# Two-layer attention and expert kernel: turned scores and scores for the maxima coupled across the halves of the array

## The edit

The loops that issued the two scores and then the two turned tiles become one loop. It issues the turned tile of rows 0-63, the score of rows 64-127, the turned tile of rows 64-127, the score of rows 0-63. Each turned tile waits for its own bank directly ahead of itself; before, both banks were waited for ahead of the first. The wait for `max_done` stays at the head of the step. `scores_ready` is signalled by the score that comes last. In steps without turned tiles, or without scores, the others are issued alone. The warming matmuls of the first steps move behind the loop.

```diff
-                    for a in range(2):
-                        rows = slice(ROWS * a, ROWS * (a + 1))
-                        last = te.matmul(ps_s[place][:, a, :], qx[slot][rows, h2, P * qt:P * (qt + 1)],
-                                         kx[slot][rows, h2, :], start=True, stop=True)
-                    last.then_inc(scores_ready, 1)
-                    if unit == OWN and u < LAG:
-
-                        keep_warm(2)
+                    scores = [(ps_s[place][:, a, :], qx[slot][ROWS * a:ROWS * (a + 1), h2, P * qt:P * (qt + 1)],
+                               kx[slot][ROWS * a:ROWS * (a + 1), h2, :]) for a in range(2)]
+                    warm = 2 if unit == OWN and u < LAG else 0
+                else:
+                    scores, warm = [], 0
                 at = tile_at(step, LAG)
-                if at and at[1] % PAIR == 0:
+                turned = at is not None and at[1] % PAIR == 0
+                if turned:
                     unit, u = at
...
-                    for a in range(2):
+                for a in range(2):
+
+                    if turned:
+                        bank, rows = BANK[("turned", u + a), unit], slice(ROWS * a, ROWS * (a + 1))
                         wait_bank_free(pe, ("turned", u + a), unit)
-                    for a in range(2):
-                        bank, rows = BANK[("turned", u + a), unit], slice(ROWS * a, ROWS * (a + 1))
                         te.matmul(ps_side[bank], kx[slot][rows, h2, P * kt:P * (kt + 1)], qx[slot][rows, h2, :],
                                   start=True, stop=True).then_inc(filled[bank], 1)
+                    if scores:
+                        out, q, k = scores[1 - a]
+                        last = te.matmul(out, q, k, start=True, stop=True)
+                        if a:
+                            last.then_inc(scores_ready, 1)
+                keep_warm(warm)
```

## The program it belongs to

```python
x = x + _L0_attn_ref(_layernorm(x), ...)    # 8 sequences
x = x + _L0_ffn_ref(_layernorm(x), ...)     # experts, with a count over all tokens
x = x + _L1_attn_ref(_layernorm(x), ...)
x = x + _L1_ffn_ref(_layernorm(x), ...)
# attention, per head:
attn = softmax(q @ k.T)      # 512 x 512
out = attn @ v
```

## The kernel as it stood

| what | before |
|---|---|
| time, median of 3 runs | 588.23 us (588.0 to 589.13) |
| the profiled execution: its time, span of its slowest core | 588.52 us, 586.6 us |
| TensorE matmuls, busy | 473.5 us (81%) |
| VectorE, busy | 462.2 us (79%) |
| ScalarE, busy | 361.7 us (62%) |
| maxima (L1109): 288, mean; VectorE's idle time before them | 1206 ns; 39.7 us |
| exponentials (L770): 576, mean; ScalarE's idle time before them | 594 ns; 103.7 us |
| turned tiles (L923): 576; TensorE's idle time before them | 57.6 us, of which 45.3 us ended by an exponential |
| scores (L904): 576; TensorE's idle time before them | 23.0 us, of which 15.5 us ended by a maximum |
| chain that ended last: TensorE, VectorE, ScalarE | 50%, 12%, 11% |

### Profiler output for the unedited kernel

The page is one execution under the profiler, slowest core; times in us unless marked ns, Lnnn a source line. Parts: engine busy times, 40 slices in busy tenths (PEclk is TensorE's granted clock), DMA queues, the critical chain, the costliest instruction groups (busy, mean ns, idle before and its releaser), DMA issues.

```text
span 586.6 us, 9999 instructions; the slowest of 8 cores (582.7 to 586.6 us)
## 1 busy us (share of the span) xinstructions
PE 473.5 (81%) x3133; PEld 159.1 (27%) x3133; DVE 462.2 (79%) x772; ACT 361.7 (62%) x690; POOL 180.9 (31%) x319
## 2 busy tenths in 40 slices
PE   5988688878898989888898788877887944778685
PEld 2422122322332232324223222311222610112243
DVE  6698698988889799888989898999992548791566
ACT  2127587778777878676787688677687120578111
POOL 7163035325332630353164136300316130000013
PEclk8899899999999999999999899999999995799989
DMA  1324301320131033012212300310000014000000
GB/s 36 86 48 134 77 20 24 66 51 2 31 69 40 1 66 74 2 29 62 50 39 48 69 23 19 71 32 3 2 1 3 1 26 92 2 2 2 1 1 18
DMA packets 24914, 20.85 MB, mean 36 GB/s; under 512 B 7512, under 2 KB 22432, under 8 KB 24864
## 3 DMA queue, kind: packets, MB, share of 16 engines
q1 hardware_dynamic: 24864, 20.23, 14.9%
HBM read 4.43 MB, written 0.26 MB: 8 GB/s over the span
## 4 chain that ended last, share of the span: by engine, by line
PE 50%; DVE 12%; ACT 11%; SPq 10%; issue 10%; DMA 4%; POOLq 2%; POOL 0%; DVEq 0%; ACTq 0%
PE ps_pv L937 19%; PE ps_ring L923 11%; ACT prob L770 10%; PE ps_s L904 7%; DVE negmax L1109 5%; SPq L636 5%; DMA qkx<-negT 4%; SPq L650 3%; PE ps_ring L978 3%; PE ps_pv L864 2%; PE ps_ring L1019 1%; SPq L639 1%; DVE stats L1128 1%; DVE pv_turned L1147 1%; PE ps_ring L1026 1%
## 5 line engine op out<-in xcount | busy, mean ns | idle before, releaser
L770 ACT ACTIVATE prob<-ps_ring 128x512 f32<-128x512 f32 x576 | 312.5, 594 | 103.7 <-PE ps_ring L923 96.5
L1109 DVE TENSOR_REDUCE negmax<-ps_s 128x2 f32<-128x1024 f32 x288 | 341.4, 1206 | 39.7 <-PE ps_s L904 38.0
L937 PE MATMUL ps_pv<-prob,vx 128*32 128x512 f32 (+1 forms) x1264 | 158.2, 573 | 4.3 <-ACT prob L770 1.2
L923 PE MATMUL ps_ring<-qkx 64*128 64x512 bf16 x576 | 112.8, 383 | 57.6 <-ACT prob L770 45.3
L904 PE MATMUL ps_s<-qkx 64*128 64x512 bf16 x576 | 115.8, 399 | 23.0 <-DVE negmax L1109 15.5
L904 PEld LDWEIGHTS ps_s<-qkx 64*128 64x128 bf16 x576 | 27.9, 94 | 150.7 <-issue 79.3
L481 POOL TENSOR_TENSOR negparts<-negmax,one 128x16 bf16<-128x16 f32 x36 | 8.0, 222 | 193.1 <-DVE negmax L1109 193.0
L923 PEld LDWEIGHTS ps_ring<-qkx 64*128 64x128 bf16 x576 | 33.7, 94 | 113.3 <-issue 89.9
L864 PE MATMUL ps_pv<-zeros,identb 128*128 128x512 bf16 x168 | 46.1, 409 | 13.9 <-POOL identb L668 2.6
L1147 DVE STREAM_TRANSPOSE pv_turned<-ps_pv 128x512 f32<-128x512 f32 x36 | 25.7, 713 | 36.6 <-PE ps_pv L937 34.9
L706 POOL TENSOR_SCALAR var_eps<-moments 128x4 f32<-128x4 f32 x18 | 4.2, 235 | 121.5 <-DVE moments L1135 121.5
(11 more groups left out here) (197 smaller groups left out, 393.5 us busy)
## 6 DMA issues: line engine op xcount, KB each, us to landing
qkx<-parts SPq DMA_DIRECT2D x216, 64.0 KB, 2.0
qkx<-negT SPq DMA_DIRECT2D x144, 3.0 KB
x_before<-in_x SPq DMA_DIRECT2D x8, 256.0 KB, 2.9
w_sb<-in_w SPq DMA_DIRECT2D x2, 512.0 KB
qkx<-zeros SPq DMA_DIRECT2D x28, 32.0 KB, 1.9
out<-prob SPq DMA_DIRECT2D x2, 128.0 KB, 1.7
raw<-in_wd SPq DMA_DIRECT2D x1, 176.0 KB, 2.5
wv<-in_wv SPq DMA_DIRECT2D x2, 64.0 KB, 3.0
```

The source lines that it names most:

```text
L770: sc.activation(prob[:, b % P_RING, hh, :], ps_side[bank], ACT.Exp).then_inc(copied[bank], 1)
L923: te.matmul(ps_side[bank], kx[slot][rows, h2, P * kt:P * (kt + 1)], qx[slot][rows, h2, :], start=True, stop=True).then_inc(filled[bank], 1)
L937: last = te.matmul(ps_pv[32 * hh:32 * (hh + 1), cols], vx[unit % 2][:, kt, HG * g + hh, :], prob[:, b % P_RING, hh, cols], start=(kt == co ...
L1109: ve.tensor_reduce(negmax[:, unit % 2, u + 1 - PAIR:u + 1], ps_s[pair_place(unit, u)][:], X, ALU.max, negate=True).then_inc(max_done, 1)
```

## Measured

Run time stayed within half a per cent, down by 0.49%.

The kernel went from 588.23 us (587.55 to 589.39, 7 runs) to 585.5 us (584.0 to 587.76, 7 runs): 0.9951 of the time before, 95% interval 0.9929 to 0.9973, so 2.7 us less by the medians. One run of 594.04 us, in which two cores had a clock of 0.906, counts in the median alone and not in the range or the ratio. The profiled execution took 587.76 us; its slowest core spans 586.0 us, the median core of either die 580.5 and 580.3 us (before 584.3 and 584.7).

A forecast was written before the change was run, and what follows sets the result against it. The prediction took TensorE's issue order as the limit, with ScalarE and VectorE hanging on it: 18 us saved on waits for exponentials, a third taken back for VectorE, so 12 us less, 576 us, between 563 and 589 us.

The forecast's parts named there:

- The first turned tile ahead of the scores shortens the cycle from 2.78 to 2.56 us: Cycle between blocks of four exponentials, no other work: first turned tile goes 0.22 us sooner, without waiting for the second's bank.
- 17 waits of TensorE for exponentials in 100 us, 0.25 us saved on each, 18 us in all: TensorE's waits for an exponential's bank: 4.3 us saved in 100, 18 us over the 415 us with both kinds of scores.
- VectorE can't follow all of it, a third back: VectorE, busy 52.59 of 60 us, gets maxima later behind the second bank's wait: a third of 18 us lost, leaving 12.
- The second bank's wait holds back the scores and VectorE starves: Rival, at the second turned tile's bank: late maxima delay the next pair, 11 us added over 415 us, 599 us; slower 0.19.

## Looking back

### Why the prediction was right about the cycle and wrong about the gain

The prediction gave 576 us, 12 us less than before, with a range of 563 to 589 us. The time was 585.5 us: inside the range and the way that was forecast, but with a gain of 2.7 us.

**The main cause: the gain was turned into another wait, that for the loads of the negated maxima, which the prediction did not list.** A turned tile has the negated maxima as further rows of its product; SyncE loads these rows for each group of 16 tiles, and the first turned tiles of a group wait for the loads. With these waits taken out of both kernels (the loads run, but into a tile that nobody reads), the change is worth 11.1 us (582.25 us in the old order, 571.13 us in the new one); as made it is worth 2.7 us. So 8.4 us were lost to this wait (the two gains were timed apart; by their ratios they are 1.9% and 0.5%). TensorE's time in it rose from 11.4 to 28.3 us.

- *Half of the loss: the new order put the scores behind the wait.* The kernel before issued both scores of a step and then waited for the loads; the changed one waits first, so VectorE stands as well: 17.0 us ahead of the maxima of these steps, where it was 0.8 us. With only this undone, the scores ahead of the wait and all else as changed, the kernel took 578.76 us, 0.9879 of before (0.9845 to 0.9912) instead of 0.9951 (0.9929 to 0.9973). That is 0.7% of some 587 us, about 4 us, half of the loss; VectorE's idle time in these steps fell to 1.2 us and TensorE's wait to 14.2 us. In the old order the same misplacement alone cost 2.0 us (1.0034).
- *The other half was not taken apart.* With the scores ahead, taking the wait away altogether still brings 0.9879 down to 0.9731, 1.5%, but only 0.7% (1 to 0.9932) in the old order, though the wait is not much longer, 14.2 against 11.4 us. One reading is that the steps, now faster, reach the loads earlier: the four loads of a group keep their issuing queue for 3.03 us, in the place shown behind other loads, and that does not shrink when the matmuls get ahead. Another is that the steps with the scores ahead have the old order of matmuls again; at 0.22 us in each of 34 cycles that would be 7.5 us at most, an estimate. No run separates the two; one with these loads on a queue of their own was not made.

**The first turned tile ahead of the scores shortens the cycle from 2.78 to 2.56 us: right.** The trace after has 2.56 us from one block of four exponentials to the next in the place shown. Of the 143 such cycles 60 have no other TensorE work between them; their median fell from 2.78 to 2.65 us, and to 2.56 us with the waits for the loads taken out.

**17 waits of TensorE for exponentials in 100 us, 0.25 us saved on each, 18 us in all: the waits went, even more of them than that.** They fell from 45.3 us to 7.4 us, and 4.7 us before the PV sums. What comes out in time without the loads' wait, 11.1 us, lies close to the 12 us of the forecast, in part by luck: over the whole span the waits were 96 and not the 70 of that rate, and a wait that goes is not time that goes. With each turned tile waiting for its own bank alone, in the old order, they fell to 13.6 us (and 5.8 us before the PV sums) and the time by 0.2%, 585.66 us, because two scores still stood behind the PV sum and the cycle stayed at 2.78 us. What counts is the cycle: 0.22 us in each of the 60 cycles are 13 us, an estimate.

**VectorE can't follow all of it, a third back: this is the step that failed. It was the only deduction, 6 us of 18, and the wait for the loads stood in the sum at nothing.** The prediction took a third of its 18 us back because VectorE was busy already. With the loads' wait taken away, VectorE is the engine that TensorE waits for (25.3 us ahead of the turned tiles), which agrees with the idea; how much of the gain that took was not measured by itself. But as made, three quarters of the 11.1 us came to nothing, not a third of 18 us, and by the loads. Before the change their wait was 11.4 us with one of 4.0 us, and it ended waits of the very matmuls whose place the diff changed: the row was in the trace. But the waits were read from 200 to 300 us, and there it is small:

```profile
PE ps_ring L923 <- DMA qkx<-negT: 0.6, 1, 0.6
```

**The second bank's wait holds back the scores and VectorE starves: the danger was of the right kind, but at the wrong wait.** With the scores ahead of the loads' wait and the second score still behind the second bank's own wait, VectorE's idle time ahead of the maxima was 34.9 us (median of the cores), below the 38.6 us of before: that wait did no harm that shows. What harms is to hold both scores behind both banks: the new order with the scores ahead of the loads' wait, but both banks waited for first, took 587.83 us against 586.71, no gain, with VectorE idle 43.6 us. So neither part gives the gain; they work together: the first turned tile must go out ahead of the scores, or the cycle stays, *and* must not wait for the second's bank, or it holds the scores.

**The slowest core.** In the profiled execution the cores lie between 578.1 us at a mean granted clock of 0.968 and 586.0 us at 0.948. On the slowest one the clock was 1.00 until a wait of 2.81 us for the loads and 0.57 in the 5 us around its end, and the eight PV matmuls there took 1.93 instead of 1.06 us. The metric is the slowest core, so such a stretch counts in full. Over six runs of the changed kernel the slowest core spans 3.8 us more than the median core, on average; with the loads' waits taken out 1.7 us (4 runs), and in the kernel before 1.4 us (11 runs). So some 2 of the 8.4 us are this spread, an estimate; how much of it the clock makes was not measured by itself.

In the place shown a ready score in the free half of the array did not pass the turned tile that waited. The Trainium skill says so too (TensorE: Matmul & The Clock Gate, section The mechanism): matmuls start and end in program order, also those of different tiles of the array; the trace agrees, both scores began with or after the turned tile, 2.81 us late.

### What to carry to other kernels

When two streams of work are woven into one queue, every wait of one becomes a wait of the other: list all semaphores of the step, not only those that the change is about, and put the rare long one (here a load) behind the work that does not need it. Read the waits over the whole span: a wait that is small in a window, or small before, can take the gain; take it away in both orders to see what the change is worth without it. And try the two halves of such a change one by one: here each alone gave nothing or 0.2%, and both together, with the scores ahead of the loads' wait, 1.2%.

### What the runs showed of the hardware that I had not expected

A load of 3 KB kept its issuing queue at least as long as one of 64 KB: four in a row took 3.03 us, 0.70 us each by the median, while six loads of 64 KB took 3.97 us, 0.56 us each by the median. And on the slowest core a wait of 2.81 us on TensorE cost more than its own length, since the granted clock of the 5 us around its end was 0.57; on four other cores waits of 2.43 to 2.62 us in the same place left it at 1.00.
